# Second bias on VectorE and up weights by DMA, in the visits of a mixture-of-experts kernel

**Trace summary.** The page is one execution under the profiler, slowest core; times in us unless marked ns, Lnnn a source line. Parts: engine busy times, 40 slices in busy tenths (PEclk is TensorE's granted clock), DMA queues, the critical chain, the costliest instruction groups (busy, mean ns, idle before and its releaser), DMA issues.

```text
span 457.1 us, 12921 instructions
## 1 busy us (share of the span) xinstructions
PE 378.1 (83%) x3155; PEld 331.5 (73%) x3155; DVE 333.1 (73%) x1774; ACT 283.1 (62%) x873; POOL 260.7 (57%) x311
## 2 busy tenths in 40 slices
PE   5479988988888898988773166799999999999994
PEld 2347777877777777777662055799989999999993
DVE  5456899999999999998877537566666666665552
ACT  0258989888888898888812032355656555665662
POOL 7211225566565655555557657773777777754443
PEclk9558999999999999999985567899999999999998
DMA  7731111211222000000001112220212111111010
GB/s 246 233 103 54 54 52 62 80 48 54 78 72 81 20 22 29 27 27 29 27 27 39 46 39 58 61 61 26 58 58 58 56 58 57 50 35 37 32 37 25
DMA packets 17351, 26.43 MB, mean 58 GB/s; under 512 B 5632, under 2 KB 10112, under 8 KB 17280
## 3 DMA queue, kind: packets, MB, share of 16 engines
q0 software_dynamic: 6144, 13.64, 9.6%
q1 hardware_dynamic: 10704, 11.82, 8.2%
q10 hardware_dynamic: 432, 0.13, 0.1%
HBM read 16.67 MB, written 8.91 MB: 56 GB/s over the span
## 4 chain that ended last, share of the span: by engine, by line
DVE 35%; PE 27%; issue 16%; POOL 11%; ACT 6%; DMA 2%; DVEq 1%; POOLq 0%; ACTq 0%
PE bank L739 11%; PE bank L750 9%; DVE z L855 8%; POOL out L436 5%; POOL rows_by_pair L381 3%; DVE bn L821 3%; ACT p L478 2%; PE bank L652 2%; ACT w L467 2%; PE bank L730 2%; DVE cols L870 2%; DVE rows L1019 1%; PE bank L751 1%; ACT h L500 1%; PE bank L692 1%
## 5 line engine op out<-in xcount | busy, mean ns | idle before, releaser
L739 PE MATMUL bank<-x_all,WS 128*128 x620 | 104.7, 293 | 9.1 <-issue 4.7
L1152 DVE SCALAR_TENSOR_TENSOR XR<-bank,XR 128x128 f32 x155 | 54.3, 351 | 68.6 <-PE bank L751 64.6
L551 ACT ACTIVATE gT<-bank,WS 128x128 f32<-128x128 f32 x310 | 90.5, 371 | 19.6 <-PE bank L739 19.5
L750 PE MATMUL bank<-experts,gT 128*128 x620 | 96.3, 279 | 0.0
L739 PEld LDWEIGHTS bank<-x_all,WS 128*128 128x128 f32 x620 | 84.6, 198 | 13.2 <-issue 7.5
L436 POOL DMA_INDIRECT out<-XR x64 | 62.7, 980 | 45.9 <-DVE XR L1152 36.7
L750 PEld LDWEIGHTS bank<-experts,gT 128*128 128x128 f32 x620 | 83.8, 196 | 0.0
L478 ACT ACTIVATE p<-z,nmax 128x128 f32<-128x128 f32 x256 | 82.0, 409 | 0.4 <-PE bank L619 0.3
L427 POOL DMA_INDIRECT XR<-rows_by_pair,row_at x64 | 61.6, 963 | 25.2 <-issue 15.5
L381 POOL DMA_INDIRECT rows_by_pair<-R,slot_i x64 | 65.6, 1025 | 14.8 <-issue 14.0
L637 PE MATMUL bank<-h,pT 128*128 128x132 f32 (+2 forms) x512 | 68.7, 277 | 0.0
(11 more groups left out here) (138 smaller groups left out, 593.1 us busy)
## 6 DMA issues: line engine op xcount, KB each, us to landing
x_all<-in_x SPq DMA_DIRECT2D x16, 256.0 KB, 2.6
xT<-in_xT SPq DMA_DIRECT2D x16, 256.0 KB, 3.0
experts<-in_w SPq DMA_DIRECT2D x2, 1024.0 KB, 8.5
adj_all<-in_adj SPq DMA_DIRECT2D x16, 64.0 KB, 2.9
rows_by_pair<-R,slot_i POOLq DMA_INDIRECT x64, 2.3
XR<-rows_by_pair,row_at POOLq DMA_INDIRECT x64, 2.5
out<-XR POOLq DMA_INDIRECT x64, 2.3
experts<-b_parts SPq DMA_DIRECT2D x24, 0.2 KB
```

The lines of the kernel that those rows point to most:

```text
L551: last = act.activation(gT[u % RING][:, i, :], up_ps[u % UPS][:, i * P:(i + 1) * P], ACT.Gelu, bias=WS[u % RING][:, B1C + i:B1C + i + 1])
L739: last = mm(up_ps[u % UPS][:, i * P:(i + 1) * P], WS[u % RING][:, i * P:(i + 1) * P], tile, start=True, stop=True)
L750: mm(ps, gT[u % RING][:, i, :], parts[i], start=(i == 0), stop=False)
L1152: stt(total, down_ps[u % RING][:, 0:P], weight, total, ALU.mult, ALU.add).then_inc(combined, 1)
```

**Starting point.**

| | us |
|---|---|
| median of 3 runs | 460.09 (457.8 to 460.11) |
| profiled execution, its own time | 458.92 |
| span of that execution | 457.1 |
| TensorE (PE) busy | 378.1 (83%) |
| VectorE (DVE) busy | 333.1 (73%) |
| ScalarE (ACT) busy | 283.1 (62%) |
| GpSimd (POOL) busy | 260.7 (57%) |
| packets of the DMA engines, mean | 58 GB/s |

**Computes.**

```python
x = x + gat(layernorm(x), adj)                     # 4 heads
xn = layernorm(x)
probs = softmax(xn @ gate_w + gate_b)              # 8 experts
cw = top-2 of probs, zero elsewhere
for e in range(8):
    h = gelu(xn @ W1[e] + b1[e])                   # W1[e]: 128 x 256
    y = h @ W2[e] + b2[e]                          # W2[e]: 256 x 128
    out += cw[:, e] * y
x = x + out
```

**Change tried.**

`down` keeps only its two products. VectorE adds the weighted bias row to the tile's row before the combine, from a table of b2 that is broadcast to all partitions. The up weights (with b1 beside them) stay in DRAM, and SyncE issues one DMA for each visit into one of eight buffers. The splitting of b2 in three parts and the loading of w1 and b1 to SBUF are gone, and w2 is loaded after the last group.

```diff
+    STAGES = 8
-        experts = sb("experts", [P, E, EXP])
+        w2_all = sb("w2_all", [P, E, FC * P])
+        b2_all = sb("b2_all", [P, E, P])
-        WS = [sb(f"WS{i}", [P, STAGED]) for i in range(RING)]
+        WS = [sb(f"WS{i}", [P, STAGED]) for i in range(STAGES)]
...
+            sp.dma_start(w2_all[:], w2).then_inc(w2_in, 16)
+            sp.dma_start(b2_all[:].rearrange("p e n -> p (e n)"), b2.partition_broadcast(P)).then_inc(b2_in, 16)
+            visits = Listed(sp, mybir.EngineType.SP)
+            sp.wait_ge(table_made, 1)
+            for u in range(UNITS):
+                if u >= STAGES:
+                    sp.wait_ge(gelu_made, u - STAGES + 1)
+                sp.dma_start(WS[u % STAGES][:], flat1(w1[bass.ds(visits.expert(u), 1), :, :])).then_inc(staged[u % STAGES], 16)
...
-                pe.wait_ge(staged, u + 1)
+                pe.wait_ge(staged[u % STAGES], 16 * (u // STAGES + 1))
...
                 for i in range(FC):
-                    mm(ps, gT[u % RING][:, i, :], parts[i], start=(i == 0), stop=False)
-                mm(ps, ones[:], b2_rows, start=False, stop=True).then_inc(down_done, 1)
+                    last = mm(ps, gT[u % RING][:, i, :], parts[i], start=(i == 0), stop=(i == FC - 1))
+                last.then_inc(down_done, 1)
...
+            pe.wait_ge(w2_in, 16)
...
             def first_norm(q):
                 dve.wait_ge(x_in[q % LOADS], 16 * (q // LOADS + 1))
+                if q >= 1:
+                    dve.wait_ge(ln1_made, q)
...
                 take_centred()
-                split_b2()
...
-            def stage(u, expert):
-                dve.tensor_copy(WS[u % RING][:], expert).then_inc(staged, 1)
...
+            def add_bias(u, total, weight, b2_row):
+                if u >= 1:
+                    dve.wait_ge(combined, u)
+                stt(total, b2_row, weight, total, ALU.mult, ALU.add).then_inc(biased, 1)
+
             def combine(u, total, weight):
+                dve.wait_ge(biased, u + 1)
                 dve.wait_ge(down_done, u + 1)
-                if u >= 1:
-                    dve.wait_ge(combined, u)
                 stt(total, down_ps[u % RING][:, 0:P], weight, total, ALU.mult, ALU.add).then_inc(combined, 1)
...
             for u in range(UNITS):
                 total, weight = row_of(u)
-                visits.address(total, weight)
-                if u + RING < UNITS:
-                    expert = expert_at(u + RING)
-                    visits.address(expert)
+                b2_row = bias_at(u)
+                visits.address(total, weight, b2_row)
+                add_bias(u, total, weight, b2_row)
                 combine(u, total, weight)
-                if u + RING < UNITS:
-                    stage(u + RING, expert)
                 if u % 2 == 0:
                     prepare(u // 2 + AHEAD_XN)
```

More of the change, by code:

```diff
@@ L24, with bass_gat_moe_kernel @@
 from contextlib import ExitStack
-def bass_gat_moe_kernel(nc, x, xT, adj, w_rows, w_cols, att_cols, gate_w, gate_b, w1, b1, w2, b2,
+def bass_gat_moe_kernel(nc, x, xT, adj, w_rows, w_cols, att_cols, gate_w, gate_b, w1, w2, b2,
                         plan, out):
@@ L57, in bass_gat_moe_kernel @@
     CW, NIL, ID, RS, MEAN, VAR, ROW = P, P + E, P + E + 1, P + E + 2, P + E + 3, P + E + 4, P + 2 * E
-    B1C, W2C, B2C, EXP = F, F + FC, F + FC + FC * P, F + FC + FC * P + P // 2
+    B1C = F
     STAGED = F + FC
+    STAGES = 8
     HALF = E // 2
@@ L80, in bass_gat_moe_kernel @@
     ALL = GROUPS * H
-    N_CONST = 13 + HN
+    N_CONST = 12 + HN
     TOPS = 14
@@ L110, in bass_gat_moe_kernel @@
         att = sb("att", [P, 2 * H])
-        experts = sb("experts", [P, E, EXP])
-        B2P = 32
-        b2_raw = sb("b2_raw", [B2P, 3, E * P // B2P])
-        b2_parts = sb("b2_parts", [B2P, 3, E * P // B2P], bf16)
+        w2_all = sb("w2_all", [P, E, FC * P])
+        b2_all = sb("b2_all", [P, E, P])
         consts = sb("consts", [P, PLAN])
@@ L193, in bass_gat_moe_kernel @@
         gate_in = sem("gate_in")
-        b2_made, b2_placed = sem("b2_made"), sem("b2_placed")
-        b2_in, expert_in, b2_chain = sem("b2_in"), sem("expert_in"), sem("b2_chain")
+        b2_in, w2_in, biased = sem("b2_in"), sem("w2_in"), sem("biased")
         cols_set = sem("cols_set")
@@ L217, in bass_gat_moe_kernel @@
         row_in = sems("row_in", ROWS_IN)
-        xn_m, xT_done, xT_m, staged = sem("xn_m"), sem("xT_done"), sem("xT_m"), sem("staged")
+        xn_m, xT_done, xT_m = sem("xn_m"), sem("xT_done"), sem("xT_m")
+        staged = sems("staged", STAGES)
         up_done, gelu_made, down_done, combined = sem("up_done"), sem("gelu_made"), sem("down_done"), sem("combined")
@@ L290, in address, with flat1 @@
                     self.eng.lower_ap(ap)
+        def flat1(ap):
+            return ap.rearrange("a p n -> (a p) n")
         def flat(ap):
@@ L358, in _ @@
             pool.memset(minus_half[:], -0.5).then_inc(pool_const, 1)
-            pool.memset(experts[:, :, B2C:EXP], 0.0).then_inc(pool_const, 1)
             pool.wait_ge(pool_const, N_CONST)
@@ L551, in gelu @@
                     last = act.activation(gT[u % RING][:, i, :], up_ps[u % UPS][:, i * P:(i + 1) * P], ACT.Gelu,
-                                          bias=WS[u % RING][:, B1C + i:B1C + i + 1])
+                                          bias=WS[u % STAGES][:, B1C + i:B1C + i + 1])
                 last.then_inc(gelu_made, 1)
@@ L738, in up, with down @@
                 for i in range(FC):
-                    last = mm(up_ps[u % UPS][:, i * P:(i + 1) * P], WS[u % RING][:, i * P:(i + 1) * P], tile,
+                    last = mm(up_ps[u % UPS][:, i * P:(i + 1) * P], WS[u % STAGES][:, i * P:(i + 1) * P], tile,
                               start=True, stop=True)
                 last.then_inc(up_done, 1)
-            def down(u, parts, b2_rows):
+            def down(u, parts):
                 ps = down_ps[u % RING][:, 0:P]
@@ L756, in expert_at @@
             def expert_at(u):
-                whole = experts[:, bass.ds(visits.expert(u), 1), :]
-                return [flat(whole[:, :, W2C + i * P:W2C + (i + 1) * P]) for i in range(FC)], flat(whole[:, :, B2C:EXP]).bitcast(bf16)
+                whole = w2_all[:, bass.ds(visits.expert(u), 1), :]
+                return [flat(whole[:, :, i * P:(i + 1) * P]) for i in range(FC)]
+            pe.wait_ge(w2_in, 16)
             for t in range(AHEAD_XT):
@@ L768, in _ @@
             for u in range(UNITS):
-                parts, b2_rows = expert_at(u)
-                visits.address(*parts, b2_rows)
+                parts = expert_at(u)
+                visits.address(*parts)
                 if u + AHEAD_UP < UNITS:
@@ L777, in _ @@
                     up(u + AHEAD_UP, tile)
-                down(u, parts, b2_rows)
+                down(u, parts)
         @block.vector
@@ L831, in aggregate @@
                 return last
[L833 to L845, removed]
             def score_unit(u):
@@ L1127, in _ @@
             dve.wait_ge(table_made, 1)
-            dve.wait_ge(expert_in, 16 * 3)
-            dve.wait_ge(b2_placed, 16 * 3 * E)
-            def stage(u, expert):
-                dve.tensor_copy(WS[u % RING][:], expert).then_inc(staged, 1)
+            dve.wait_ge(b2_in, 16)
             def prepare(t):
@@ L1145, in prepare, with combine @@
                    ALU.subtract, ALU.mult).then_inc(xn_m, 1)
-            def combine(u, total, weight):
-                dve.wait_ge(down_done, u + 1)
+            def add_bias(u, total, weight, b2_row):
                 if u >= 1:
                     dve.wait_ge(combined, u)
+                stt(total, b2_row, weight, total, ALU.mult, ALU.add).then_inc(biased, 1)
+            def combine(u, total, weight):
+                dve.wait_ge(biased, u + 1)
+                dve.wait_ge(down_done, u + 1)
                 stt(total, down_ps[u % RING][:, 0:P], weight, total, ALU.mult, ALU.add).then_inc(combined, 1)
             visits = Listed(dve, mybir.EngineType.DVE)
-            expert_at = lambda u: flat(experts[:, bass.ds(visits.expert(u), 1), 0:STAGED])
+            bias_at = lambda u: flat(b2_all[:, bass.ds(visits.expert(u), 1), :])
             def row_of(u):
@@ L1160, in row_of @@
                 return row[:, 0:P], row[:, CW:ROW][:, bass.ds(visits.column(u), 1)]
-            for u in range(RING):
-                stage(u, expert_at(u))
             for t in range(AHEAD_XN):
@@ L1219 @@
         "gate_b": ready(L0_ffn_gate_b),
-        "w1": ready(np.asarray(L0_ffn_W1).transpose(1, 0, 2)),
-        "b1": ready(np.asarray(L0_ffn_b1).reshape(E, F // P, P).transpose(2, 0, 1)),
+        "w1": ready(np.concatenate([np.asarray(L0_ffn_W1), np.asarray(L0_ffn_b1).reshape(E, F // P, P).transpose(0, 2, 1)], axis=2)),
         "w2": ready(np.asarray(L0_ffn_W2).reshape(E, F // P, P, P).transpose(2, 0, 1, 3).reshape(P, E, F)),
```

**Outcome.** The edit cost 2.0% of the run time.

The changed kernel takes 467.78 us (median of 4 runs, 467.5 to 470.69) against 459.98 us before: the ratio is 1.0195, 95% interval 1.0145 to 1.0246. It is slower by 7.8 us. The profiled execution took 467.53 us, its span is 465.8 us.

What follows compares the result with a forecast made beforehand. TensorE was taken to bound the visits. Dropping its bias pass saves 16 us, VectorE's equal length gives back about a quarter, and staging costs nothing: 12 us saved, 448 us predicted, range 439 to 462.

Steps and rivals of the forecast that it cites:

- TensorE would need about 0.99 us per visit: In the visits, taking away the bias pass saves TensorE 0.11 us each, 16 us over some 150 visits.
- VectorE's visit becomes 1.03 us on average.: In VectorE's visit: about 0.39 us plus 0.51, and some 0.26 us for normalising every second visit.
- That is as long as TensorE's new visit, so I give back about a quarter.: In the visits, VectorE equals TensorE, so about a quarter of the 16 us is lost, leaving 12 us saved.
- The other side: In the visits, VectorE's serial pair with register work and table loads takes 1.2 us, ending at 474 us; slower 0.16.
- A slow SyncE: In the visits, SyncE slow to compute addresses and issue DMAs would also make the kernel slower; slower 0.16.
- Staging by DMA priced at nothing: In the visits, DMA of 132 KB each, about 130 GB/s, asked for seven visits ahead, costs nothing.

**Why the prediction was wrong.**

The forecast was 448 us, 12 us faster; the measured time is 467.8 us, 7.8 us slower. The main cause: VectorE, busy for 72 us of 100 only, became the pacing engine, at 1.16 us per visit against TensorE's 1.10 before. Its bias add and its combine wait for each other, and the register work for the next visit's addresses, some 0.6 us, starts only once the combine in front has started. The number that shows it: with the same work and the same waits, and only the setting of one of the three addresses (three register operations) moved from behind the combine to behind the add, the kernel took 444.5 us.

- **"TensorE would need about 0.99 us per visit", 16 us less.** The mechanism was right, the size too large. With the add left out TensorE paced, at 1.030 us per visit; from staging alone to staging without any bias it was 450.5 to 440.9 us, 9.6 us. The 0.11 us was read in a visit with no transpose behind the bias product. In the visits with a transpose nothing was saved: from the first weight load of `down` through the transpose to the next `up` the median was 0.61 us with the product and 0.64 us without, where a visit with no transpose went from 0.56 to 0.45 us (300 to 400 us, staging by DMA in both). That is half of 0.11 us for each visit.
- **"VectorE's visit becomes 1.03 us on average."** This is the step that failed: the term for VectorE's series was too small, 0.39 us for the add, 0.51 for registers and half of 0.26 for the normalising. The measured visit is 1.16 us. Its regular step is 1.08 us: from combine to add it takes 0.66 us, not 0.51. I had read the 0.51 from the start of the copy to the next combine (290.27 to 290.78 us), but the register work had begun with the combine of 290.00, ahead of the copy. The normalising, which I had added in full, costs 0.06 us more in its visit (0.72 from combine to add), since register work runs beside it. On top come the table loads, 0.37 us every eighth visit, and further pauses of about 0.36 us once in some eleven visits. Before, VectorE mostly waited for TensorE (64.6 us in front of the combines), and such pauses could hide in that; in a serial chain they count in full, 0.08 us per visit. 1.157 less 1.03 is 0.13 us, or 20 us over 155 visits, which is the miss. I had named table loads, but only for the case against me.
- **"That is as long as TensorE's new visit, so I give back about a quarter."** Where two engines come out equal, I took nearly the faster one's gain. The slower one sets the pace.
- **The other side, "1.2 us per visit, 474 us", with slower at 0.16.** This was the case that came, at 1.16 us. A slow SyncE, named beside it, was not the cause: with all of its DMAs in place and VectorE's register work split, the kernel took 444.5 us.
- **Staging by DMA priced at nothing.** Right as to cost, and short of a gain. Alone it made the kernel 8.3 us faster (450.5 against 458.8 us). The copies on VectorE had slowed the first eight visits, 19.8 us before and 16.9 us with DMA, and behind them TensorE's granted clock had fallen to 0.50 from 292 to 294 us, where with DMA it was full from 286 us on; what share each had was not separated. With the add on VectorE beside it this gain was gone: up to visit 16 the changed kernel takes 30.2 us, as the kernel before. Issuing one such DMA takes SyncE 0.34 us in the median.

The parts add up roughly: staging by DMA alone gives -8.3 us, the add on VectorE alone +18.0 us (476.75 against 458.79 us), together +9.7 us, and 7.8 us were measured.

**What to carry to other kernels.**

An engine that reads idle in the profile may have no room: count the register work between its instructions, and ask of each piece which open wait it stands behind. When a dependent pair of instructions is put on an engine that sets addresses at run time, spread the register work over both gaps; neither gap alone can hide it. And where a change makes two engines equally long, price it by the slower one with its periodic costs in it.

**What the runs showed of the hardware.**

In the changed kernel the register operations on VectorE's sequencer take 40 to 58 ns (ALU_OP, median 45) and 62 to 121 ns (FUSED_REGOPS, median 65), and three runtime addresses with them about 0.6 us. They ran beside an executing instruction, and in these visits never with an open wait on the instruction in front of them: in the kernel with all of that work ahead of the combine the add waited from 337.70 us and began at 338.08, and the first register operation behind it at 338.1. In the changed kernel none of the 155 visits has one between the start of the add and that of the combine.

The Trainium skill, in "Perfetto Trace Analysis", section "Per-instruction lifecycle: what the profiler-reported window actually captures", has a VectorE instruction pushed into a wait queue, with the sequencer then ready for the next one while it waits. These traces do not agree, at least where register operations follow: they stood still through the wait, 0.38 us in the example above, and the measurement decides.

Reading the table of visits took 344 ns at the median as a TENSOR_LOAD on VectorE's sequencer and 298 ns on SyncE's. The Trainium skill, in "DMA: Bandwidth & Descriptors", section "Latency and other measured facts", puts the floor of a `tensor_load` at about 600 ns; the ones here, from a table in SBUF, are shorter.

The order of two waits in front of one instruction was worth 0.07 us per visit and, all told, 12.8 us (480.58 against 467.78 us; 1.0482 against 1.0195 of the kernel before). The wait written first is on the instruction itself, and the one written last is an operation of the sequencer in front of it. With the wait that ends last on the instruction, the combine started 0.04 us after the add's end; with it on the sequencer, 0.11 us.
